# A new order of slots for the pipelined four-head attention of a conditioned transformer layer

## The diff under test

The turns of the maxima go from slot 4t-1 to 4t (the first of each four stays at 4t+1, and the exception at slot 8 falls in with the rest). A reciprocal of 128x512 becomes four of 128x128 in four successive slots, and the product with it comes two slots later. Projection parts are packed into fewer slots with wider gaps between units, and three of the four output projections of the first batch element that ran inside pass 1 come up to 13 slots later, the first among them, so the second norm and its turns come one to three slots later too. The load of the second batch element moves from pass 0, slot 0, to pass -1, slot 40. One half of the conditioning of the second norm ("scale", h = 1) is loaded to the place of the exponentials and is computed in pass -1 (slots 53 to 61); the other half ("shift") is loaded at the end of pass -1, and is computed in slots 10 to 13 of pass 0.

```diff
@@ -141,7 +141,7 @@
     wt_raw = [[at(f"wt_raw_attn{h}", [P, KD, D], p_place + h * 4 * TILE) for h in range(2)],
-              [at(f"wt_raw_ffn{h}", [P, KD, D], xnT_place + (1 - h) * 4 * TILE) for h in range(2)]]
+              [at(f"wt_raw_ffn{h}", [P, KD, D], (xnT_place, p_place)[h]) for h in range(2)]]
     w_raw = {"k": at("w_raw_k", [P, 2, KD, HALF], pf_place), "q": at("w_raw_q", [P, 2, KD, HALF], halves_place),
@@ -220,21 +220,21 @@
                  (-1, "v", 0, 2, [57, 58, 59, 60], 61),
-                 (0, "k", 0, 2, [0, 1, 2, 3], 4), (0, "q", 0, 2, [5, 6, 7, 8], 9), (0, "v", 0, 3, [10, 11, 12, 13], 14),
-                 (0, "k", 0, 3, [17, 18, 19, 20], 22), (0, "q", 0, 3, [24, 24, 25, 26], 27),
-                 (0, "k", 1, 0, [34, 35, 36, 37], 39), (0, "q", 1, 0, [40, 40, 41, 42], 43), (0, "v", 1, 0, [44, 45, 46, 47], 48),
-                 (0, "k", 1, 1, [49, 50, 51, 52], 56), (0, "q", 1, 1, [57, 58, 58, 59], 60),
-                 (1, "v", 1, 1, [0, 1, 2, 3], 4), (1, "k", 1, 2, [5, 5, 6, 6], 8), (1, "q", 1, 2, [9, 9, 10, 10], 11),
-                 (1, "v", 1, 2, [12, 13, 14, 14], 15), (1, "o", 0, 0, [16, 16, 17], 18),
-                 (1, "k", 1, 3, [20, 20, 21, 21], 23), (1, "q", 1, 3, [24, 24, 25, 26], 27), (1, "o", 0, 1, [28, 29, 30], 31),
-                 (1, "v", 1, 3, [32, 33, 33, 34], 35), (1, "o", 0, 2, [36, 36, 37], 38), (1, "o", 0, 3, [40, 40, 41], 42)]
+                 (0, "k", 0, 2, [0, 0, 1, 2], 3), (0, "q", 0, 2, [5, 5, 6, 7], 8), (0, "v", 0, 3, [11, 11, 12, 13], 14),
+                 (0, "k", 0, 3, [17, 18, 19, 20], 22), (0, "q", 0, 3, [24, 24, 25, 25], 26),
+                 (0, "k", 1, 0, [36, 36, 37, 37], 39), (0, "q", 1, 0, [41, 41, 42, 42], 43), (0, "v", 1, 0, [45, 46, 47, 47], 49),
+                 (0, "k", 1, 1, [51, 52, 53, 54], 55), (0, "q", 1, 1, [57, 57, 58, 58], 59),
+                 (1, "v", 1, 1, [0, 1, 2, 2], 3), (1, "k", 1, 2, [5, 5, 6, 6], 7), (1, "q", 1, 2, [9, 9, 10, 10], 11),
+                 (1, "v", 1, 2, [13, 14, 14, 15], 16), (1, "k", 1, 3, [18, 18, 19, 20], 22), (1, "q", 1, 3, [24, 24, 25, 25], 26),
+                 (1, "o", 0, 0, [29, 29, 30], 30), (1, "v", 1, 3, [32, 33, 34, 35], 36), (1, "o", 0, 1, [38, 38, 39], 39),
+                 (1, "o", 0, 2, [41, 41, 42], 42), (1, "o", 0, 3, [44, 44, 45], 45)]
         OPENING_UNITS = 7
...
-        TURNS = sorted([({2: 8}.get(t, SUB * t + (1 if t % 4 == 0 else -1)), "neg", (t + 2) // NH, (t + 2) % NH // 2)
+        TURNS = sorted([(SUB * t + (t % 4 == 0), "neg", (t + 2) // NH, (t + 2) % NH // 2)
                         for t in range(0, NH, 2)]
-                       + [(24, "x", 1, 0), (26, "x", 1, 1), (28, "x", 1, 2), (30, "x", 1, 3)]
-                       + [(52, "f", -1, 0), (53, "f", -1, 1), (54, "f", -1, 2), (55, "f", -1, 3)])
+                       + [(19, "x", 1, 0), (21, "x", 1, 1), (27, "x", 1, 2), (30, "x", 1, 3)]
+                       + [(53, "f", -1, 0), (54, "f", -1, 1), (56, "f", -1, 2), (57, "f", -1, 3)])
@@ -251,18 +251,18 @@
         COPY_AT = {16 * (hp // 2) + (24 if hp % 2 else 16): hp for hp in range(NH)}
-        RECIP_AT = {16 * g + 25: g for g in range(2 * NG)}
-        NORM_AT = {16 * g + 27: g for g in range(2 * NG)}
-        ATTN_AT = {28: 0, 44: 1, 60: 2, 76: 3, 108: 4, 110: 5, 124: 6}
+        RECIP_AT = {16 * g + 25 + c: (g, c) for g in range(2 * NG) for c in range(SUB)}
+        NORM_AT = {16 * g + 29: g for g in range(2 * NG)}
+        ATTN_AT = {31: 0, 46: 1, 62: 2, 78: 3, 110: 4, 113: 5, 126: 6}
         LAST = 2 * NG - 1
...
                          54: [(1, 4)], 58: [(1, 5)], 60: [(1, 6)], 62: [(1, 7)]},
-                    0: {11: [(0, 8)], 12: [(0, 9)], 20: [(0, 10)], 21: [(0, 11)], 28: [(0, 12)], 29: [(0, 13)],
-                        35: [(0, 14)], 36: [(0, 15)], 44: [(1, 0)], 45: [(1, 1)], 52: [(1, 2)], 53: [(1, 3)],
+                    0: {10: [(0, 8)], 11: [(0, 9)], 19: [(0, 10)], 20: [(0, 11)], 28: [(0, 12)], 29: [(0, 13)],
+                        35: [(0, 14)], 36: [(0, 15)], 45: [(1, 0)], 46: [(1, 1)], 51: [(1, 2)], 52: [(1, 3)],
                         61: [(1, 4)], 62: [(1, 5)]},
-                    1: {3: [(0, 6)], 4: [(0, 7)], 12: [(0, 8)], 13: [(0, 9)], 20: [(0, 10)], 21: [(0, 11)],
+                    1: {3: [(0, 6)], 4: [(0, 7)], 13: [(0, 8)], 14: [(0, 9)], 19: [(0, 10)], 20: [(0, 11)],
                         28: [(0, 12)], 29: [(0, 13)], 35: [(0, 14)], 36: [(0, 15)]}}
@@ -276,8 +276,8 @@
         FIRST_ORDER = [0, 2, 1, 3, 4, 5]
-        UP_AT = {57: (0, [0]), 57.5: (0, [1]), 58: (0, [2]), 59: (0, [3]),
-                 60: (1, [0]), 61: (1, [1]), 62: (1, [2]), 63: (1, [3])}
+        UP_AT = {58: (0, [0]), 58.5: (0, [1]), 59: (0, [2]), 59.5: (0, [3]),
+                 61: (1, [0]), 61.5: (1, [1]), 62: (1, [2]), 63: (1, [3])}
         F_LAG = 1
@@ -289,17 +289,17 @@
-        WT_LOAD_AT = {(-1, 63): 1, (0, 5): 0}
-        CONDITION_AT = {4: (1, [0, 1, 2, 3]), 12: (0, [0, 1, 2, 3])}
-        T_COPY_AT, T_TURN_AT, MODULATION_AT = {5: 1, 13: 0}, {6: 1, 14: 0}, {7: "scale", 15: "shift"}
-        T_BANKS = [[ps[4], ps[5]], [TR, TR]]
-        MOD_BANK = [[ps[7], ps[6]], [TR, TR]]
-        MOMENTS_AT, ROWS_AT = 15, {16: 0, 17: 1, 19: 2, 20: 3}
+        WT_LOAD_AT = {(-1, 42): 1, (-1, 63): 0}
+        CONDITION_AT = {(-1, 53): 1, (0, 10): 0}
+        T_COPY_AT, T_TURN_AT, MODULATION_AT = {(-1, 54): 1, (0, 11): 0}, {(-1, 55): 1, (0, 12): 0}, {(-1, 61): "scale", (0, 13): "shift"}
+        T_BANKS = [[ps[4], ps[5]], [TR, U]]
+        MOD_BANK = [[ps[7], ps[6]], [TR, U]]
+        MOMENTS_AT, ROWS_AT = 12, {13: 0, 14: 1, 15: 2, 16: 3}
         RESID_AT = {7: 0, 13: 1, 17: 2, 21: 3}
-        MOMENTS2_AT, ROWS2_AT = 46, [48, 48, 49, 49]
+        MOMENTS2_AT, ROWS2_AT = 49, [51, 51, 52, 52]
@@ -468,7 +468,7 @@
                         if (hp, kt) == (0, 0):
-                            wait(pe, mod_done, 1)
+                            wait(pe, mod_summed, 3)
                         if g % 2 == 0 and kt % 2 == 0:
@@ -483,7 +483,7 @@
                     if part == 0:
-                        wait(pe, recip_done, g)
+                        wait(pe, recip_done, SUB * g)
                     if g == 0 and part == 0:
@@ -557,8 +557,8 @@
                                 wait(pe, *turn_bank_freed(b, i))
-                                if b == 0 and when in (8, 17):
-                                    pe.wait_ge(mod_summed, 3 if when == 8 else 4)
+                                if (b, when) == (0, 17):
+                                    pe.wait_ge(mod_summed, 4)
                                 pe.transpose(TR[0:2 * TT, 0:P], neg_max[:, n % 2].rearrange("p h q -> p (h q)"),
@@ -574,14 +574,16 @@
                                 last.then_inc(turned, 1)
-                        if b == 0 and tau in CONDITION_AT:
-                            h, ks = CONDITION_AT[tau]
-                            if ks[0] == 0:
-                                pe.wait_ge(neg_copied, 3 - h)
-                            for k in ks:
+                        if (b, tau) in CONDITION_AT:
+                            h = CONDITION_AT[b, tau]
+                            if h == 0:
+                                pe.wait_ge(neg_copied, 3)
+                            else:
+                                pe.wait_ge(mod_summed, 2)
+                            for k in range(KD):
                                 condition(1, h, k)
-                        if b == 0 and tau in T_TURN_AT:
-                            turn_condition(1, T_TURN_AT[tau])
+                        if (b, tau) in T_TURN_AT:
+                            turn_condition(1, T_TURN_AT[b, tau])
                         for when in (tau, tau + 0.5):
@@ -734,6 +736,7 @@
                         act.wait_ge(w_lo_done, len(W_PIECES) - W_FIRST)
+                        act.wait_ge(t_ready, 3)
                     for tau in range(64):
@@ -767,8 +770,8 @@
                             copy_u(COPY_AT[64 * b + tau])
-                        if b == 0 and tau in T_COPY_AT:
-                            copy_condition(1, T_COPY_AT[tau])
+                        if (b, tau) in T_COPY_AT:
+                            copy_condition(1, T_COPY_AT[b, tau])
                         if b == -1 and tau in W_SPLIT_AT:
@@ -890,14 +893,16 @@
-                def reciprocals(group):
-                    wait(dve, sums_done, 2 * group + 2)
-                    wait(dve, normed, group)
-                    dve.reciprocal(recip[:], SUM[:]).then_inc(recip_done, 1)
+                def reciprocals(group, part):
+                    if part == 0:
+                        wait(dve, sums_done, 2 * group + 2)
+                        wait(dve, normed, group)
+                    c = slice(part * P, (part + 1) * P)
+                    dve.reciprocal(recip[:, c], SUM[:, c]).then_inc(recip_done, 1)
...
                     wait(dve, u_copied, 2 * group + 2)
-                    wait(dve, recip_done, group + 1)
```

(25 more changed lines are left out.)

## What the kernel has to compute

```python
xn = _modulate(_layernorm(x, ln1_w, ln1_b), shift_a, scale_a)      # t_emb @ wt_attn + bt_attn
q, k, v = heads(xn @ wq + bq), heads(xn @ wk + bk), heads(xn @ wv + bv)
attn = softmax(einsum('bhqd,bhkd->bhqk', q, k) / sqrt(hd))
x = x + (merge(einsum('bhqk,bhkd->bhqd', attn, v)) @ wo + bo)
xn = _modulate(_layernorm(x, ln2_w, ln2_b), shift_f, scale_f)      # t_emb @ wt_ffn + bt_ffn
x = x + (gelu(xn @ w1 + b1, approximate=False) @ w2 + b2)
```

## The kernel as it stood

| | before |
|---|---|
| median of 3 runs | 502.68 us (502.02 to 502.97) |
| profiled execution, its own time | 498.62 us |
| its span (slowest core) | 497.1 us |
| TensorE busy | 441.3 us (89%) |
| VectorE busy | 278.8 us (56%) |
| ScalarE busy | 175.8 us (35%) |
| GpSimd busy | 133.0 us (27%) |
| granted clock, core of the page (all cores) | 0.952 (0.952 to 0.972) |
| spans of the cores | 484.1 to 497.1 us |

### Its profile

How to read it: one execution, slowest core, us unless ns; L and a number is a source line. 1 busy time by engine, 2 the same in 40 slices (tenths; PEclk the granted TensorE clock), 3 DMA queues, 4 the chain that set the end, 5 groups by cost and what they waited for, 6 DMA issues and landing times.

```text
span 497.1 us, 6974 instructions; the slowest of 8 cores (484.1 to 497.1 us)
## 1 busy us (share of the span) xinstructions
PE 441.3 (89%) x2108; PEld 301.7 (61%) x2108; DVE 278.8 (56%) x346; ACT 175.8 (35%) x248; POOL 133.0 (27%) x82
## 2 busy tenths in 40 slices
PE   5899789877888788898897689899999999999997
PEld 5668445433453344555563244588888888888885
DVE  5446544487373453735547978975353566554333
ACT  0463334344234243342234465241222443323310
POOL 4065125423123313452133541504022001120000
PEclk9999999888799599898899888999999999999999
DMA  7936943214022044131232203262221246322002
GB/s 178 323 120 147 215 146 84 66 31 98 0 64 64 0 113 101 27 77 27 65 86 64 86 21 86 64 203 95 86 84 44 84 131 200 95 86 84 1 0 84
DMA packets 23347, 45.11 MB, mean 91 GB/s; under 512 B 3472, under 2 KB 3600, under 8 KB 23312
## 3 DMA queue, kind: packets, MB, share of 16 engines
q1 hardware_dynamic: 23312, 44.68, 32.1%
HBM read 29.92 MB, written 2.10 MB: 64 GB/s over the span
## 4 chain that ended last, share of the span: by engine, by line
PE 69%; DVE 15%; issue 9%; DMA 3%; ACT 2%; DVEq 0%; SPq 0%; POOL 0%; ACTq 0%; POOLq 0%
PE ps L509 15%; PE st_pair L628 8%; PE s_pair L628 8%; PE ps L441 7%; PE s_pair L548 6%; PE ps L477 5%; PE ps L451 5%; PE st_pair L534 4%; PE ps L394 4%; DVE neg_max L924 3%; DVE recip L896 3%; PE ps L492 3%; DMA stack<-rows 2%; DMA xz<-x_part 1%; DVE staging L888 1%
## 5 line engine op out<-in xcount | busy, mean ns | idle before, releaser
L924 DVE TENSOR_REDUCE neg_max<-s_pair 128x2 f32<-128x1024 f32 x60 | 73.2, 1221 | 99.9 <-PE s_pair L548 97.4
L767 ACT ACTIVATE probs<-st_pair 128x1024 f32<-128x1024 f32 x64 | 65.4, 1023 | 96.7 <-PE st_pair L534 96.6
L1091 POOL TENSOR_TENSOR x_sums<-probs 128x1024 f32<-128x1024 f32 x16 | 38.5, 2409 | 129.0 <-ACT probs L767 102.0
L548 PE MATMUL s_pair<-stack 96*128 96x512 f32 x120 | 45.2, 460 | 9.0 <-DVE neg_max L924 7.6
L509 PE MATMUL ps<-xnT,w_ring 128*128 128x512 f32 x192 | 48.5, 400 | 3.6 <-DVE w_ring L849 1.8
L548 PEld LDWEIGHTS s_pair<-stack 96*128 96x128 f32 x120 | 19.7, 200 | 51.0 <-issue 50.2
L534 PE MATMUL st_pair<-stack 97*128 97x512 f32 x128 | 46.0, 443 | 4.6 <-ACT probs L767 3.3
L1091 POOL TENSOR_TENSOR y_sums<-probs 128x1024 f32<-128x1024 f32 x16 | 38.6, 2413 | 38.8 <-ACT probs L767 28.5
L628 PE MATMUL st_pair<-w_ring,hid 128*128 128x512 f32 x192 | 49.0, 390 | 0.0
L628 PE MATMUL s_pair<-w_ring,hid 128*128 128x512 f32 x192 | 48.8, 389 | 0.0
L1024 DVE CAST hid<-hid_full 128x512 fp32r<-128x512 f32 x32 | 13.8, 431 | 58.2 <-PE s_pair L628 56.7
(11 more groups left out here) (140 smaller groups left out, 581.0 us busy)
## 6 DMA issues: line engine op xcount, KB each, us to landing
stack<-staging SPq DMA_DIRECT2D x84, 128.0 KB, 2.4
raw<-w SPq DMA_DIRECT2D x32, 256.0 KB, 2.7
raw_high<-w SPq DMA_DIRECT2D x32, 256.0 KB, 2.7
wt_raw_attn<-wt_attn SPq DMA_DIRECT2D x4, 512.0 KB, 10.8
wt_raw_ffn<-wt_ffn SPq DMA_DIRECT2D x4, 512.0 KB, 8.3
xz<-x_part SPq DMA_DIRECT2D x2, 1024.0 KB, 8.5
stack<-staging_second SPq DMA_DIRECT2D x12, 128.0 KB, 2.4
xz<-x_part SPq DMA_DIRECT2D x2, 512.0 KB, 6.2
```

The lines of the kernel that those rows point to most:

```text
L548: pe.matmul(s_banks(b + rel, pair)[0][e][:], r(stack[0:96, 0, h % RING, (s + e) * P:(s + e + 1) * P]), r(stack[0:96, 1, h % RING, :]), sta ...
L767: act.activation(probs[:, mine, :], st_pair[:], ACT.Exp, scale=SCALE).then_inc(full_done, 1)
L924: dve.tensor_reduce(neg_max[:, h // 2 % 2, h % 2, s:s + 2], s_banks(bb, (SUB * h + s) // 2)[1][:], AX.X, ALU.max, negate=True).then_inc(ma ...
L1091: pool.tensor_tensor(y_sums[:] if y else x_sums[:, part], probs[:, 2 * (first % PRING):2 * (first % PRING) + 2, :], probs[:, 2 * (second % ...
```

## Measured

The edit saved 3.7% of the run time.

The changed kernel took 483.31 us in the median of 4 runs (482.09 to 486.90), against 502.83 us (502.02 to 514.51) for the kernel before. Now and then an execution, whatever the kernel, has a die at a lower granted clock and takes some per cent longer, as the one of 514.51 us; such a one is in the medians and not in the ratios. The ratio is 0.9629 (95% interval 0.9564 to 0.9694), so by it the changed kernel is 18.6 us faster.

A forecast was written before the change was run, and what follows sets the result against it. TensorE was taken to set the pace, its idle time in the attention passes ended mostly by VectorE. Gains of 6, 3.5 and 2.3 us made 11.8; less 2 and 4, about 6 net: 496.5 us, range 489 to 503.5.

The forecast's parts named there:

- projections closer together: Projection units in the attention passes: closer together they also leave emptier slots between them, so nothing was counted for the clock.
- four rows of waits: TensorE's waits for the last maximum (8.5 us), a maximum not yet taken (7.1), conditioning weights (2.3) and normalised rows (3.8).
- Turns of the maxima a slot later: TensorE's six turns of the maxima: one slot more should remove about 6 of 8.5 us waiting for the last maximum.
- Reciprocals in four pieces: VectorE's queue: a maximum waits behind about 0.84 us of reciprocal, not 3.35, saving 3.5 of the scores' 7.1 us.
- Conditioning of the second norm, moved into the opening: Conditioning weights come earlier, so TensorE's 2.3 us wait for them goes; the conditioning's own matmuls only change place.
- The clock: Granted clock, 0.83 in a stretch of many waits and 0.94 in a denser one: might add gain, counted as nothing.
- The end of the attention: Output projections and second norm come one to three slots later, into a stretch with VectorE busy: 2 us given back.
- The 4 us set aside for waits that turn into others: About 4 us given back because a removed wait partly becomes the next, for an exponential or a landing.

## Review

### Why the prediction was wrong

The direction was right and the size was not: 6 us forecast, 18.6 us measured (ratio 0.9629; medians of 483.31 and 502.83 us). The step that failed is the one that counted nothing for the new places of the projection units. Differences between kernels below are from such ratios and uncertain by about 4 us each.

- **The main cause was left out of the sum.** The kernel became faster mainly because a projection unit now begins at least two slots after the slot in which ScalarE reads the unit before it out of the same PSUM bank. Before, it was often one slot. K and Q units are read by VectorE too, after ScalarE, so TensorE stood still: 10.0 us of waits for the bank, 5.3 us in the changed kernel. With the old slots of the units put back alone the kernel took 494.48 us, 12.6 us slower than the changed kernel. The new slots on the kernel before, with only the later second norm that they need, took 490.86 us, 10.4 us faster, and left 1.0 of the 10.0 us of these waits. With nothing but fifteen first parts moved one slot earlier the changed kernel took 496.02 us, 14 us slower, with 9.5 us more of these waits, so it is the gap between two units that gains rather than the packing. The prediction read "projections closer together" as a risk, of emptier slots. It summed four rows of waits, 21.7 us, out of 41.1 us in the same view; a row of 4.3 us for the shared bank stood among the others. (It also put nearly all of TensorE's idle time into the two attention passes; they held 41 of 56 us.)
- **Turns of the maxima a slot later: forecast about 6 us, measured 7.6 us** (489.12 us with the old turns). The wait of 8.5 us went to zero, and 5.6 us of it came back with the old turns. This step held.
- **Reciprocals in four pieces: forecast 3.5 us gained, measured about 4.8 us lost** (476.29 us with them whole). This step had the wrong sign. The prediction took it that a shorter piece in front of a maximum means a shorter wait. But around the first output projection of the second attention pass, for one, VectorE had 2.96 us of idle time before a maximum, and the reciprocal of 3.35 us mostly ran inside it. Four pieces of 0.935 us are 3.74 us in all, and being bound to slots they meet the read-outs that TensorE does wait for: its waits for the shared bank were 5.3 us with the pieces and 1.2 us with whole reciprocals. The waits of the scores for maxima, which the pieces were to shorten, were 10.1 us with the pieces and 10.8 us without, so 0.7 us and not 3.5; before the change they were 7.1 us.
- **Conditioning of the second norm, moved into the opening: forecast 2.3 us, measured nothing** (483.54 us with it back in pass 0). With it back, TensorE waited 0.9 us for its weights, but the first pair of transposed scores of the attention passes started 1.6 us sooner. A wait on a path is worth its length only if the work moved out of its way costs nothing where it lands.
- **The clock was counted as nothing, and about half of the gain goes with it.** Cores at a mean granted clock of 0.970 to 0.972 went from 485.8 to 477.0 us, 8.8 us; the slowest cores went from 497.1 us at 0.952 to 480.6 us at 0.961, 16.5 us. The kernel's time is that of the slowest core. In the kernel with fifteen first parts one slot earlier TensorE had 9.5 us more of waits for the bank, the mean clock of all cores over four executions each was 0.961 against 0.968 in the changed kernel, and the slowest profiled core took 13.7 us more, of which about 7 us show at an equal clock. Fewer waits do not always bring as much: with the new slots alone on the kernel before, 9 us of these waits went and the mean clock of all cores rose only from 0.957 to 0.963. Which single wait brings which fall is not shown.
- **The end of the attention: 2 us given back in the forecast.** The lead fell by 12.6 us over the last ten pairs (27.5 to 14.9 us). All four output projections of the first batch element in pass 1 come later, by 4 to 13 slots, and not three of them. The first turn of the second norm waited 6.4 us for the normalised rows (3.8 before), and the first up-projections 4.2 us; the granted clock was 0.84 and 0.82 in the last two windows of 30 us before 300 us (0.94 and 0.88 before). The new slots with the later second norm, alone on the kernel before, show the same: that turn waited 6.4 us, and 12.1 us of lead went over these ten pairs. With the old slots of the units and the later second norm the turn waited 3.4 us and 9.4 us of lead went. So the later output projections make the turn's wait, and a good part of the loss stays without them; no run put the second norm back alone. The step was too small by far, and the larger gains ahead of it hid that.
- **The 4 us set aside for waits that turn into others** were right in kind: the waits for exponentials rose from 3.3 to 4.9 us, and the one for the stack's landing from 1.4 to 2.2, 2.4 us together.

What lies behind the longest single wait of the scores, 4.46 us, can be seen in the changed kernel. VectorE, then GpSimd, then TensorE (columns: start, us, engine, line):

```profile
111.28 1.31 DVE L863 CAST xnT<-xt 128x512 fp32r<-128x512 f32 x1
112.69 2.65 DVE L865 TENSOR_TENSOR xnT<-xt,xnT 128x512 fp32r<-128x512 f32 x1
```

```profile
109.93 2.37 POOL L1097 TENSOR_TENSOR x_sums<-probs 128x1024 f32<-128x1024 f32 x1 [7.15 <-ACT probs L770]
112.29 2.51 POOL L1097 TENSOR_TENSOR y_sums<-probs 128x1024 f32<-128x1024 f32 x1
```

```profile
117.40 1.19 PE L548 MATMUL s_pair<-stack 96*128 96x512 f32 x2 [4.46 <-DVE neg_max L929]
118.39 5.32 PE L441 MATMUL ps<-xnT,w_k 128*128 128x512 f32 x12
```

The three casts of the same rows before this one took 0.36 to 0.42 us, and the subtractions 0.69 us. Here each ends shortly after the GpSimd addition that it ran beside (112.30 and 114.80 us). The scores wait 4.46 us, and the next twelve matmuls take 5.32 us, at a granted clock of about 0.5, where twelve such matmuls take 2.91 us elsewhere. The Trainium skill, page "SBUF — State Buffer", section "Who interferes with whom", says that a VectorE instruction with two SBUF inputs contends with a GpSimd instruction that reads SBUF, and that the port pair which they share is an exclusive lock. The trace agrees for the subtraction: it took 2.65 us and not 0.69, and ended at 115.34 us, 0.54 us after the addition. This wait is not the work of the pieces: it is 4.5 us with whole reciprocals too.

### What to carry to other kernels

When two engines must read a shared PSUM bank one after the other, leave a full step of other work between the end of one user and the start of the next; here one slot in fifteen places was worth about 14 us of 483. Sum every row of the view of waits before choosing those that a change touches. Where cores of the same program differ in span and granted clock, as here, a TensorE wait can be worth more than its length: 9.5 us of added waits went with 13.7 us on the slowest core. Split a long instruction only where the engine has no idle gap for it: pieces tied to later slots meet work that the whole one had passed.

### What was not expected of the hardware

- A VectorE reciprocal of 128x512 from PSUM took 3349 ns and one of 128x128 took 935 ns, so a piece costs 98 ns more than a quarter of the whole (935 - 3349 / 4).
- Within one execution of one program the cores had spans from 484.1 us (clock 0.972) to 497.1 us (clock 0.952), 13 us apart, more than most parts of this change. Two cores at the same 0.972 were 3.4 us apart, so the mean clock does not account for all of it.
- Beside a GpSimd addition a VectorE cast that took 0.36 to 0.42 us the three times before took 1.31 us, and a subtraction of 0.69 us took 2.65 us.
